# A graph network's second batch norm: statistics from PSUM, and a product made twice

## The edit

The first loop now uses four PSUM banks in place of two. VectorE takes the statistics straight from PSUM, without the bias and without a copy to ZT, which keeps the first norm's output. After the second norm is closed, TensorE multiplies each span by W2 again, two spans ahead of the transposes, and ScalarE applies the norm and the ReLU from PSUM into ZT. The norm has two more small operations for the bias.

```diff
-def stats_of(g, v, out, ZT, c):
+def stats_of(g, v, out, of, c, at):
-    blocks = ZT[:, c * 256:(c + 1) * 256].rearrange("p (q e) -> p q e", e=P)
+    blocks = of[:, at * 256:(at + 1) * 256].rearrange("p (q e) -> p q e", e=P)
...
         link(v.tensor_tensor(self.scale[:, :], self.sd[:, :], g.bn[:, self.col:self.col + 1], ALU.mult))
+        if self.bias is not None:
+            link(v.tensor_tensor(self.mean[:, :], self.mean[:, :], self.bias, ALU.add))
         link(v.tensor_tensor(self.mean[:, :], self.mean[:, :], self.scale[:, :], ALU.mult))
         link(v.tensor_tensor(self.shift[:, :], g.bn[:, self.col + 1:self.col + 2], self.mean[:, :], ALU.subtract))
+        if self.bias is not None:
+            link(v.scalar_tensor_tensor(self.shift[:, :], self.scale[:, :], self.bias, self.shift[:, :], ALU.mult, ALU.add))
...
-        b2 = Norm(ph, g, "bn2", 2, psN, b1)
+        b2 = Norm(ph, g, "bn2", 2, psN, b1, g.bn[:, 5:6])
+        again = ph.sem("again")
+        banks = psM + psE
...
             for j, (a, e) in enumerate(spans):
                 pe.wait_ge(flat, j + 1)
+                if j >= 4:
+                    pe.wait_ge(kept, j - 3)
+                pe.matmul(banks[j % 4][:, 0:e - a], g.w2[:, :], ZT[:, a:e], start=True, stop=True).then_inc(done, 1)
+            b2.tensor(pe)
+
+            def repeat(j):
+                a, e = spans[j]
                 if j >= 2:
-                    pe.wait_ge(kept, j - 1)
-                pe.matmul(psM[j % 2][:, 0:e - a], g.w2[:, :], ZT[:, a:e], start=True, stop=True).then_inc(done, 1)
-            b2.tensor(pe)
+                    pe.wait_ge(relu, j - 1)
+                pe.matmul(psM[j % 2][:, 0:e - a], g.w2[:, :], ZT[:, a:e], start=True, stop=True).then_inc(again, 1)
+
+            repeat(0)
+            repeat(1)
             for j, (a, e) in enumerate(spans):
                 pe.wait_ge(relu, j + 1)
...
                 ins.then_inc(turned, 1)
+                if j + 2 < pairs:
+                    repeat(j + 2)
...
             def rectify(j):
                 a, e = spans[j]
-                act.activation(ZT[:, a:e], ZT[:, a:e], ACT.Relu, bias=b2.shift[:, :], scale=b2.scale[:, :]).then_inc(relu, 1)
+                act.wait_ge(again, j + 1)
+                act.activation(ZT[:, a:e], psM[j % 2][:, 0:e - a], ACT.Relu, bias=b2.shift[:, :], scale=b2.scale[:, :]).then_inc(relu, 1)
...
             for j, (a, e) in enumerate(spans):
                 v.wait_ge(done, j + 1)
-                v.tensor_scalar(ZT[:, a:e], psM[j % 2][:, 0:e - a], g.bn[:, 5:6], None, ALU.add).then_inc(kept, 1)
-                v.wait_ge(kept, j + 1)
-                for k in range(a // 256, e // 256):
-                    link.inc(stats_of(g, v, stats, ZT, k))
-            v.wait_ge(lk, link.n)
+                low, high = a // 256, e // 256
+                for k in range(low, high):
+                    ins = stats_of(g, v, stats, banks[j % 4], k, k - low)
+                ins.then_inc(kept, 1)
+            v.wait_ge(kept, pairs)
             b2.vector(v, link, stats)
```

More of the change, by code:

```diff
@@ L1457, in _ @@
                     v.wait_ge(zkept, c - 1)
-                    link.inc(stats_of(g, v, stats, ZT, c - 2))
+                    link.inc(stats_of(g, v, stats, ZT, c - 2, c - 2))
                 if c < fills:
@@ L1464, in _, with __init__ @@
                 v.wait_ge(zkept, c + 1)
-                link(stats_of(g, v, stats, ZT, c))
+                link(stats_of(g, v, stats, ZT, c, c))
 class Norm:
-    def __init__(self, ph, g, tag, col, bank, past=None):
-        self.g, self.col = g, col
+    def __init__(self, ph, g, tag, col, bank, past=None, bias=None):
+        self.g, self.col, self.bias = g, col, bias
         self.mv, self.dd, self.sd = ph.sb(f"{tag}_mv", [P, 2]), ph.sb(f"{tag}_dd", [P, 1]), ph.sb(f"{tag}_sd", [P, 1])
```

## The computation

```
h = relu(layernorm(x))
ef = concat([h[row], h[col]], -1)
h = relu(batch_norm1(ef @ W1 + b1))
h = relu(batch_norm2(h @ W2 + b2))
out = segment_sum(h, row)
x = x + out

batch_norm(h) = (h - mean) * rsqrt(var + 1e-5) * gamma + beta   # mean and var over all edges
```

## The kernel as it stood

| what | value |
|---|---|
| the profiled execution | 6036.12 us |
| its span in the trace | 6034.3 us |
| VectorE busy | 4436.9 us (74%) |
| GpSimd busy | 4447.0 us (74%) |
| TensorE matmuls busy | 2183.9 us (36%) |
| ScalarE busy | 1589.7 us (26%) |
| matmuls by W2 (L1571) | 2179.54 us to the last start at 2215.0 us |
| copies to ZT (L1694) | 25, median 733 ns |
| statistics of ZT (L1279), both norms | 98, median 419 ns |
| GpSimd's scatters (L1678) | 392, 440.1 us |
| last scatter of the phase (L1682) | issued at 2790.35 us |
| first gather of the next phase | 2793.88 us |

### Profiler output for the unedited kernel

One profiled execution on the slowest core, in us unless ns is written; L12 is line 12 of the kernel. 1 busy time (PEld: TensorE's weight loads), 2 busy tenths in 40 slices (PEclk: granted clock), 3 DMA queues, 4 the chain that ended last, 5 costly groups with the idle time before them and its releaser, 6 DMA issues. The chain is left out here.

```text
span 6034.3 us, 39981 instructions
## 1 busy us (share of the span) xinstructions
PE 2183.9 (36%) x7915; PEld 1440.6 (24%) x7915; DVE 4436.9 (74%) x8628; ACT 1589.7 (26%) x2988; POOL 4447.0 (74%) x4335
## 2 busy tenths in 40 slices
PE   0000000000523341002666677633357767675221
PEld 0000000000511120001444466433333434333110
DVE  9999996899488779997999688676757656663110
ACT  0000000222411131012333233255545545552000
POOL 7777777777677748777777677577767767775777
PEclk9999999999855565555888788755679889996555
DMA  1111111111277622134444334366645545553110
GB/s 46 28 28 36 29 28 32 24 26 25 80 117 122 108 59 60 50 91 131 110 110 101 54 65 64 63 101 102 100 74 89 88 74 83 87 86 76 49 47 20
DMA packets 639290, 416.98 MB, mean 69 GB/s; under 512 B 357169, under 2 KB 590548, under 8 KB 638791
## 3 DMA queue, kind: packets, MB, share of 16 engines
q0 software_dynamic: 138336, 87.62, 17.8%
q1 hardware_dynamic: 481148, 299.06, 17.0%
q10 hardware_dynamic: 19562, 27.75, 1.4%
HBM read 229.31 MB, written 187.47 MB: 69 GB/s over the span
## 5 line engine op out<-in xcount | busy, mean ns | idle before, releaser
L1015 POOL DMA_INDIRECT gin_ring<-tab,QB x784 | 788.2, 1005 | 242.0 <-issue 238.4
L1015 POOL DMA_INDIRECT c_ring<-tab,QB x784 | 772.0, 985 | 242.7 <-issue 238.3
L1989 PE MATMUL c_psU<-spline,c_hzT 97*128 97x288 f32 x1568 | 554.9, 503 | 232.3 <-DVE c_V L1944 224.1
L1678 POOL DMA_INDIRECT nodes<-H,a_out x392 | 440.1, 1123 | 175.7 <-issue 119.1
L1015 POOL DMA_INDIRECT sort_ring<-in_x_dram,sort_raw x392 | 435.1, 1110 | 119.9 <-issue 119.2
L1015 POOL DMA_INDIRECT sort_ring<-xe_tab,b_place x392 | 423.0, 1079 | 122.7 <-issue 119.2
L1015 POOL DMA_INDIRECT l_ring<-agg_tab,QA x392 | 405.2, 1034 | 119.3 <-issue 119.3
L2905 POOL DMA_INDIRECT out_dram<-out_rowr,b_out x392 | 387.5, 989 | 142.0 <-issue 119.1
L1015 POOL DMA_INDIRECT c_ring<-a_tab,b_place x392 | 392.8, 1002 | 121.7 <-issue 110.6
L1015 POOL DMA_INDIRECT l_ring<-in_x_dram,a_own x376 | 370.7, 986 | 118.8 <-issue 114.3
L1989 PEld LDWEIGHTS c_psU<-spline,c_hzT 97*128 97x128 f32 x1568 | 342.7, 233 | 363.9 <-issue 198.1
(11 more groups left out here) (637 smaller groups left out, 7638.0 us busy)
## 6 DMA issues: line engine op xcount, KB each, us to landing
a_tab<-l_rows SPq DMA_DIRECT2D x49, 468.0 KB, 3.1
tab<-c_rows SPq DMA_DIRECT2D x147, 128.0 KB, 2.1
x_lin<-c_ring SPq DMA_DIRECT2D x49, 256.0 KB, 3.1
c_din<-dst_lin SPq DMA_DIRECT2D x98, 128.0 KB, 3.3
c_ring<-tab SPq DMA_DIRECT2D x98, 128.0 KB, 3.0
c_ring<-tab,QB POOLq DMA_INDIRECT x784, 3.3
dst_lin<-c_yd SPq DMA_DIRECT2D x98, 128.0 KB, 2.8
c_xin<-x_lin SPq DMA_DIRECT2D x98, 128.0 KB, 4.0
```

What stands on the lines that cost most here:

```text
L1015: pool.indirect_dma_start(out=ring[:, at + j, :], out_offset=None, in_=table, in_offset=bass.IndirectOffsetOnAxis(ap=idx[:, w:w + 1], axis ...
L1678: pool.indirect_dma_start(out=g.nodes2, out_offset=bass.IndirectOffsetOnAxis(ap=A.out[:, w:w + 1], axis=0), in_=Z[:, w, :], in_offset=None ...
L1989: ins = pe.matmul(self.psU[i % 2][:, t, 0:288], self.hzT[c % 2][:, (2 * i + t) * P:(2 * i + t + 1) * P], w[:, :, :].rearrange("p o j -> p ...
```

## Timing with the edit

Run time stayed within half a per cent, down by 0.18%.

The changed kernel takes 6039.64 us, the median of 16 runs (6034.32 to 6049.12); the kernel before, run beside it, 6050.39 us (16 runs, 6040.72 to 6058.8). The ratio is 0.9982 with a 95% interval of 0.9975 to 0.9989: a gain of 10.75 us, 0.18%, and the interval puts it between 6.7 and 15.1 us (0.0011 and 0.0025 of 6050.39 us).

What follows compares the result with a forecast made beforehand. VectorE bounds the first loop, then TensorE, and GpSimd's scatters carry the saving: 13.4 us, less up to 2 us for statistics, 0.4 and 1 us for added work, net about 12 us. Forecast 6040 us, 6032 to 6047 in 8 of 10 cases.

Steps and rivals of the forecast that it cites:

- VectorE paced the loop, and TensorE would take over: First loop: VectorE's 1.44 us a pair falls to about 0.75 without the copy; TensorE then limits at 0.855 us.
- The aggregation 13.4 us earlier: End of the first loop: the second norm's aggregation comes at about 2204.2 us in place of 2217.64.
- Statistics from PSUM might be slower, by up to 2 us in all: First loop: VectorE's statistics may take 0.95 us a pair from PSUM, costing 2 us of the 13.4 us.
- The added work takes 1.4 us back: Between aggregation and first row: two norm operations add 0.4 us, repeated products of pairs 0 and 1 another 1 us.
- GpSimd carries it to the end of the phase: After the first row: GpSimd's scatters run without another wait, so whatever the statistics save reaches the kernel's end.
- Net 12 us, 6040 us: Whole kernel: about 12 us (0.2%) saved, 6040 us; faster by over 0.2% had 0.48, within 0.2% 0.48.
- The clock that doesn't rise: First loop: all 25 pairs take 1.71 us, aggregation near 2222, kernel about 6058 us; slower by over 0.2% had 0.04.

## Looking back

### Why the prediction was right, and where a term was off

The main cause: VectorE's copy of the second product from PSUM to SBUF, 0.73 us for each of 25 spans, stood on the path that sets the end, and the change takes it off; of its 18 us (25 times 0.73) some 14 come through, then TensorE is the limit, and the kernel became 10.75 us faster. With the copy alone put back, its result read by nothing, the stretch from the first matmul by W2 to the second norm's aggregation went from 24.1 back to 38.0 us (38.1 before the change), and the kernel took 1.0004 times the time before, with an interval of 0.9995 to 1.0013.

- **VectorE paced the loop, and TensorE would take over: right.** Before, a pair of chunks cost 1.44 us on VectorE; after, 0.86 us, with TensorE busy for 15.00 of 15.00 us. Each product at 0.86 us is half of the 1.71 us that one takes at half clock (VectorE's first starts before the change, 2181.65 and 2183.36 us); the clock row reads 1.00, the level of 2.4 GHz. The Trainium skill, "FP8 and Floating Point Precision", section TensorE Precision Notes, says that true FP32 takes 4 passes through the array; an estimate from it, 4 times 512 columns at 2.4 GHz, is 0.853 us, and the trace agrees with 0.86.
- **The aggregation 13.4 us earlier: right, measured 13.97 us** (38.10 less 24.13). The 0.57 us beyond the forecast are luck with the clock: it rose about 4.1 us after the first matmul in the profiled execution after the change (its mean is 0.50 from 2185 to 2187 us and 0.92 to 2189), and about 5.8 us after it before, the point on which the forecast was built. In the kernel with the repeats left out, whose first loop is the same, it rose after about 5.7 us (mean 0.58 from 2182 to 2184 us, the first matmul at 2178.02), and the stretch was 24.83 us, a gain of 13.27. The Trainium skill, "TensorE: Matmul & The Clock Gate", section What's actually happening, says that the point of the change varies from run to run, by 500 ns either way. The traces agree that it varies, but by more: by the clock's means it rose between about 4.0 and 5.8 us after the first matmul in six executions.
- **Statistics from PSUM might be slower, by up to 2 us in all: they aren't.** One takes a median of 419 ns from SBUF and 415 or 422 ns, by the tile, from PSUM. The Trainium skill, "VectorE: DVE Perf Modes", section The TRN2 errata, gives VectorE a fixed 120 cycles from PSUM and 58 from SBUF; an estimate by that is 65 ns more for each. The measurement shows no such step, and it decides.
- **The added work takes 1.4 us back (0.4 us of norm operations, 1 us of repeated products ahead of the first transposes): mis-sized; it measured 0.18 us**, 13.35 less 13.17 us from the aggregation to the first scatter. The step that failed is the half clock assumed for the repeats, 1.71 us each: the clock read 1.00 until 2211 us, so the first repeat and a part of the second ran at the full level. Their four matmuls took 2.63 us, in the shadow of the norm's last small operations, and were through 0.18 us before ScalarE let the first transposes start. The two added operations cost 0.45 us (1.09 us from the norm's scale to ScalarE's start, 0.64 before). The norm's second product, at half clock before, 0.58 us, took 0.38 us, which pays for almost half of that. That the clock held so long is luck and not shown to be a rule: with the repeats left out it had fallen by the norm's two products, after the same loop (mean 0.52 from 2204 to 2208 us). With the copy put back it had fallen too, before the repeats; there ScalarE was held up by them, and the added work took 1.53 us (14.70 less 13.17), close to the 1.4 forecast.
- **GpSimd carries it to the end of the phase: right.** Its wait for the first row fell from 56.5 to 42.7 us, and it waits for none after that. With the first scatter held back 13.03 us and VectorE as early as in the changed kernel, the phase became 13.74 us longer than the changed kernel's, and the total went back to 0.9996 times the time before the change.
- **Net 12 us, 6040 us: right in sum, partly by luck.** The phase, from the first matmul by W2 to the next phase's first gather, became 13.30 us shorter, as both terms came out better than forecast; the medians differ by 10.75 us, with an interval of 6.7 to 15.1 us that holds both numbers. Whether the 2.55 us between the two are noise or lost in later phases stays open: the same later work, which none of the kernels changes, took from 3236.3 to 3249.4 us in six traces. That 6039.64 us lies so near 6040 is chance in part: the gain was 1.25 us under 12, and the kernel before measured 1.80 us less than the 6052.19 us from which the forecast started.
- **The clock that doesn't rise, which would have made the kernel slower than before (6058 us), did not come**: the mean of the granted clock was 1.00 from 2190 us to the loop's end, before and after the change.

### What to carry to other kernels

Where one engine both moves a product out of PSUM and reads it again, ask whether the move is needed: here a second product on an engine with room cost 21 us of busy time and next to nothing on the path, while the copy cost 14 us there. Price work on TensorE at both clock levels: the same repeats cost nothing where the clock held into them, and 0.91 us where it had fallen before (14.70 us with the copy put back less 13.79 without repeats, one execution each, the norm's products at half clock in both). A gain of 0.2% is read from landmarks within the phase; the total of one execution varied as much as the gain.

### What the runs showed of the hardware

- VectorE's batch norm statistics of 256 columns took 419 ns from SBUF and 415 to 429 ns from PSUM (medians by tile; 429 with two banks, and for one tile with the copy put back): no cost of PSUM was to be seen.
- TensorE's idle time just before the norm doesn't tell by itself whether the clock holds: after the same loop it was 2.26 us in the changed kernel, where the clock read 1.00 until 2211 us, 1.2 us past the start of the norm's second product, and 2.27 us in the one without repeats, where its mean from 2204 to 2208 us was 0.52. What decides between the two was not settled.
- In the later loop, half-clock throughout before the change (0.50 from 2240 to 2335 us), the repeats raised the mean clock to 0.78 (2230 to 2300 us). It gained nothing there: VectorE, busy for 68.90 of those 70 us (before 68.91), sets that loop's period of 4.38 us, before and after, and from the first scatter on the phase took 563.56 us, before 563.07.
